# Half of the q projection of groups 3 to 7 in three fp32r passes, and a weight scaling moved from VectorE to GpSimd

**Trace summary.** How to read it: one execution, slowest core, us unless ns; L and a number is a source line. 1 busy time by engine, 2 the same in 40 slices (tenths; PEclk the granted TensorE clock), 3 DMA queues, 4 the chain that set the end, 5 groups by cost and what they waited for, 6 DMA issues and landing times.

```text
span 150.3 us, 2584 instructions; the slowest of 8 cores (149.5 to 150.3 us)
## 1 busy us (share of the span) xinstructions
PE 145.1 (97%) x716; PEld 107.8 (72%) x716; DVE 101.7 (68%) x322; ACT 98.3 (65%) x345; POOL 81.7 (54%) x83
## 2 busy tenths in 40 slices
PE   7999979999999999999999999999999999999992
PEld 7744336668578678957877887689768987776971
DVE  2375776354989598597969927991898497257832
ACT  3165232579966976997696779677967788763130
POOL 3033300363677785877777666665677568576100
PEclk9999999999999999999999999999999999999999
DMA  4999999488970595198079629304300520000002
GB/s 106 225 183 227 295 356 349 198 222 288 282 322 7 198 297 207 35 338 323 9 218 225 259 96 301 161 4 140 144 0 0 185 98 0 0 0 2 4 0 70
DMA packets 4958, 23.96 MB, mean 159 GB/s; under 512 B 560, under 2 KB 816, under 8 KB 2896
## 3 DMA queue, kind: packets, MB, share of 16 engines
q1 hardware_dynamic: 4896, 23.66, 50.5%
q10 hardware_dynamic: 48, 0.13, 0.3%
HBM read 23.53 MB, written 0.26 MB: 158 GB/s over the span
## 4 chain that ended last, share of the span: by engine, by line
PE 91%; DVE 5%; issue 1%; ACT 1%; POOL 0%; DVEq 0%; POOLq 0%
PE bank L342 18%; PE bank L327 17%; PE bank L444 5%; PE bank L483 5%; PE bank L410 5%; PE bank L479 5%; PE bank L363 4%; PE bank L365 4%; PE bank L295 4%; PE bank L469 3%; PE bank L306 3%; PE bank L524 2%; PE bank L283 2%; PE bank L392 2%; PE bank L417 2%; PE bank L459 1%
## 5 line engine op out<-in xcount | busy, mean ns | idle before, releaser
L1017 POOL TENSOR_TENSOR wo_lo<-wo_raw,wo_hi 128x512 fp32r<-128x512 f32 x32 | 40.4, 1276 | 11.8 <-ACT wo_hi L556 11.6
L327 PE MATMUL bank<-wq_raw,xT 128*128 128x512 f32 x64 | 30.2, 596 | 0.2
L342 PE MATMUL bank<-wkv_raw,xT 128*128 128x256 f32 x128 | 30.1, 379 | 0.0
L342 PEld LDWEIGHTS bank<-wkv_raw,xT 128*128 128x128 f32 x128 | 23.5, 190 | 3.2 <-issue 0.5
L556 ACT ACTIVATE wo_hi<-wo_raw 128x512 fp32r<-128x512 f32 x32 | 20.3, 639 | 0.0
L907 DVE CUSTOM_DVE_ANT_0 sc<-bank,cst 128x128 f32<-128x128 f32 x32 | 7.4, 287 | 18.0 <-PE bank L410 18.0
L995 POOL TENSOR_TENSOR rc_q<-rc_q,rs_q 128x512 f32<-128x512 f32 x8 | 12.9, 1607 | 11.6 <-DVE rs_q L825 11.6
L327 PEld LDWEIGHTS bank<-wq_raw,xT 128*128 128x128 f32 x64 | 11.0, 190 | 8.9 <-issue 8.5
L692 ACT ACTIVATE sc<-sc,scmin 128x128 f32<-128x128 f32 x32 | 12.5, 403 | 1.7 <-DVE scmin L907 1.7
L363 PE MATMUL bank<-wo_hi,o_r 128*128 128x512 f32 x28 | 13.5, 483 | 0.0
L604 ACT ACTIVATE es_q<-bank,nmax_q 128x128 f32<-128x128 f32 x32 | 11.3, 370 | 1.3 <-DVE rs_q L825 1.3
(11 more groups left out here) (125 smaller groups left out, 323.3 us busy)
## 6 DMA issues: line engine op xcount, KB each, us to landing
wq_raw<-wq_dram SPq DMA_DIRECT2D x8, 1024.0 KB, 10.3
wo_raw<-wo_dram SPq DMA_DIRECT2D x8, 1024.0 KB, 6.7
wkv_raw<-wkv_dram SPq DMA_DIRECT2D x8, 512.0 KB, 7.8
effT<-fwT_dram SPq DMA_DIRECT2D x4, 256.0 KB, 6.4
cst<-consts_dram SPq DMA_DIRECT2D x1, 512.0 KB, 15.1
x_ident<-x_own_dram SPq DMA_DIRECT2D x1, 320.0 KB, 4.4
x_ident<-x_past_dram SPq DMA_DIRECT2D x1, 256.0 KB, 7.4
mT<-mag_dram SPq DMA_DIRECT2D x1, 256.0 KB, 9.7
```

Of the source, the lines that this page charges most:

```text
L327: mm = pe.matmul(q_bank[:, :], xT[:, k, OWN, :], wq_raw[u % QBUF][:, k, :], start=first, stop=last)
L342: mm = pe.matmul(kv_made_in[:, t, :, :], xT[:, k, t, :], wkv_raw[u % KVBUF][:, k, :], start=k == 0, stop=k == KT - 1)
L1017: pool.tensor_tensor(wo_lo[g % OBUF][:, h, :], wo_raw[g % 2][:, h, :], wo_hi[g % OBUF][:, h, :].bitcast(F32), ALU.subtract).then_inc(wo_lo ...
```

**Starting point.**

| what | value |
|---|---|
| time, median of 3 runs | 152.99 us (152.44 to 153.82) |
| the profiled execution's own time | 152.39 us |
| its span on the slowest core | 150.3 us (149.5 to 150.3 over the cores) |
| granted TensorE clock | 0.999 to 1.0 on all cores |
| busy: TensorE, VectorE, ScalarE, GpSimd | 145.1, 101.7, 98.3, 81.7 us |
| chain that ended last, by engine | TensorE 91%, VectorE 5% |
| ScalarE copy wo_hi, 128x512 to fp32r, mean | 639 ns |
| GpSimd rest wo_lo, 128x512, mean | 1276 ns |

**Task.**

```python
x = x + 0.5 * ffn(layernorm(x))           # ffn: (x @ W.T + x @ A.T @ B.T) / column_norm(W + B @ A) * magnitude
x = x + attn(layernorm(x), Wq, Wk, Wv, Wo)
x = x + 0.5 * ffn(layernorm(x))

# attn: 32 heads of 128, 8 groups of k and v, window 64
q, k, v = h @ Wq, h @ Wk, h @ Wv
o_lin = gla_scan(softmax(q), softmax(k), v, log_sigmoid(k) / 16)   # S = S * exp(g_t) + k_t v_t ; o_t = q_t S
y = sliding_window_attn(rope(q), rope(k), v)
o = bf16(0.5 * y + 0.5 * o_lin) @ Wo
```

**Modification.** For u = 3 to 7 the first two of the four contraction steps of q(u) no longer run as one fp32 matmul each, but as three fp32r matmuls: hi by hi, hi by lo, lo by hi. ScalarE rounds Wq to `wq_hi`, one step (128x512) after split_wo(u, 2) and one after soften(u+1), for the group u+3; GpSimd subtracts to get `wq_lo`. xT is split once. There is one buffer of `wq_hi` and `wq_lo`. The scaling of effT (four multiplications) and the sum over its rows (three additions) go from VectorE, where they stood at the start of units 1 to 6, to GpSimd ahead of the units.

```diff
+SPLIT_FROM = 3
+SPLIT_K = KT // 2
             def project_q(u, parts):
                 for k in parts:
                     first, last = k == 0, k == KT - 1
-                    mm = pe.matmul(q_bank[:, :], xT[:, k, OWN, :], wq_raw[u % QBUF][:, k, :], start=first, stop=last)
-                if last:
-                    mm.then_inc(q_made, 1)
+                    if u < SPLIT_FROM or k >= SPLIT_K:
+                        mm = pe.matmul(q_bank[:, :], xT[:, k, OWN, :], wq_raw[u % QBUF][:, k, :], start=first, stop=last)
+                        continue
+                    pe.wait_ge(xT_lo_made, 1)
+                    pe.wait_ge(wq_lo_made, (u - SPLIT_FROM) * SPLIT_K + k + 1)
+                    pe.matmul(q_bank[:, :], xT_hi[:, k, :], wq_hi[:, k, :], start=first, stop=False)
+                    pe.matmul(q_bank[:, :], xT_hi[:, k, :], wq_lo[:, k, :], start=False, stop=False)
+                    mm = pe.matmul(q_bank[:, :], xT_lo[:, k, :], wq_hi[:, k, :], start=False, stop=last)
+                mm.then_inc(q_made if last else q_front_made, 1)
+            def round_wq(g, k):                                   # ScalarE
+                if not SPLIT_FROM <= g < KVH:
+                    return
+                act.wait_ge(wq_in[g % QBUF], 16 * (g // QBUF + 1))
+                act.wait_ge(q_front_made, g)
+                act.activation(wq_hi[:, k, :], wq_raw[g % QBUF][:, k, :], ACT.Copy).then_inc(wq_hi_made, 1)
...
+            act.wait_ge(xT_made[1], 2)
+            act.activation(xT_hi[:, :, :], xT[:, 0:SPLIT_K, OWN, :], ACT.Copy).then_inc(xT_hi_made, 1)
             exp_q(0)
...
                 if not last:
                     split_wo(u, 2)
+                    round_wq(u + 3, 0)
                     bend_gates(u + 1)
...
                 if not last:
                     soften(u + 1)
+                    round_wq(u + 3, 1)
...
             for u in range(UNITS):                                # VectorE
-                if 1 <= u <= KT:
-                    dve.wait_ge(ffn_made, 2)
-                    dve.tensor_tensor(effT[:, u - 1, :], effT[:, u - 1, :], colscale[:, :], ALU.mult)\
-                       .then_inc(eff_scaled, 1)
-                if KT < u < UNITS - 1:
-                    for a in ((1,), (2, 3))[u - KT - 1]:
...
-                        dve.tensor_tensor(colscale[:, :], effT[:, 0, :] if a == 1 else colscale[:, :], effT[:, a, :],
-                                          ALU.add).then_inc(eff_summed, 1)
...
+            def rest_wq(g, k):                                    # GpSimd
+                if not SPLIT_FROM <= g < KVH:
+                    return
+                pool.wait_ge(wq_hi_made, (g - SPLIT_FROM) * SPLIT_K + k + 1)
+                pool.tensor_tensor(wq_lo[:, k, :], wq_raw[g % QBUF][:, k, :], wq_hi[:, k, :].bitcast(F32),
+                                   ALU.subtract).then_inc(wq_lo_made, 1)
+            def scale_eff():
+                pool.wait_ge(ffn_made, 2)
+                pool.wait_ge(scale_made, 1)
+                pool.wait_ge(xn_made[1], 3)
+                for k in range(KT):
+                    pool.tensor_tensor(effT[:, k, :], effT[:, k, :], colscale[:, :], ALU.mult).then_inc(eff_scaled, 1)
+            def sum_eff():
+                pool.wait_ge(eff_scaled, KT)
+                pool.wait_ge(ffn_scaled, 2)
+                for a in range(1, KT):
...
+                    pool.tensor_tensor(colscale[:, :], effT[:, 0, :] if a == 1 else colscale[:, :], effT[:, a, :],
+                                       ALU.add).then_inc(eff_summed, 1)
+            scale_eff()
             rope_q(0)
             rope_k(0)
             scale_q(0)
             scale_k(0)
+            sum_eff()
+            pool.wait_ge(xT_hi_made, 1)
+            pool.tensor_tensor(xT_lo[:, :, :], xT[:, 0:SPLIT_K, OWN, :], xT_hi[:, :, :].bitcast(F32), ALU.subtract)\
+                .then_inc(xT_lo_made, 1)
             for u in range(UNITS):
                 if not last:
                     rope_q(u + 1)
                 if u >= 1:
                     widen_o(u - 1)
+                    rest_wq(u + 2, 1)
                 split_wo(u, 0)
                 split_wo(u, 1)
...
                     split_wo(u, 2)
                     scale_q(u + 1)
+                    rest_wq(u + 3, 0)
                     scale_k(u + 1)
                     split_wo(u, 3)
```

More of the change, by code:

```diff
@@ L100, in layer_program @@
         wq_raw = [sb(f"wq_raw{i}", [P, KT, QW]) for i in range(QBUF)]
+        wq_hi = sb("wq_hi", [P, SPLIT_K, QW], F32R)
+        wq_lo = sb("wq_lo", [P, SPLIT_K, QW], F32R)
+        xT_hi = sb("xT_hi", [P, SPLIT_K, P], F32R)
+        xT_lo = sb("xT_lo", [P, SPLIT_K, P], F32R)
         wkv_raw = [sb(f"wkv_raw{i}", [P, KT, 2 * D]) for i in range(KVBUF)]
@@ L165, in layer_program @@
         wo_hi_made, wo_lo_made = sem("wo_hi_made"), sem("wo_lo_made")
+        q_front_made, wq_hi_made, wq_lo_made = sem("q_front_made"), sem("wq_hi_made"), sem("wq_lo_made")
+        xT_hi_made, xT_lo_made = sem("xT_hi_made"), sem("xT_lo_made")
         tables_in, lora_in, mag_in, fw_in = (
@@ L887, in _ @@
                 last = u == UNITS - 1
-                if 1 <= u <= KT:
-                    dve.wait_ge(ffn_made, 2)
-                    dve.tensor_tensor(effT[:, u - 1, :], effT[:, u - 1, :], colscale[:, :], ALU.mult)\
-                       .then_inc(eff_scaled, 1)
-                if KT < u < UNITS - 1:
-                    for a in ((1,), (2, 3))[u - KT - 1]:
-                        dve.wait_ge(eff_scaled, KT)
-                        if a > 1:
-                            dve.wait_ge(eff_summed, a - 1)
-                        dve.tensor_tensor(colscale[:, :], effT[:, 0, :] if a == 1 else colscale[:, :], effT[:, a, :],
-                                          ALU.add).then_inc(eff_summed, 1)
                 copy_kr(u)
@@ L1018, in split_wo @@
                                    ALU.subtract).then_inc(wo_lo_made, 1)
+            def scale_eff():
[8 more added lines that the diff above has]
+                for a in range(1, KT):
+                    if a > 1:
+                        pool.wait_ge(eff_summed, a - 1)
+                    pool.tensor_tensor(colscale[:, :], effT[:, 0, :] if a == 1 else colscale[:, :], effT[:, a, :],
+                                       ALU.add).then_inc(eff_summed, 1)
             def widen_o(u, heads=slice(0, GRP), part=0):
```

**After the run.** Run time went up by 6.2%.

| | before | after |
|---|---|---|
| time, median | 152.72 us (6 runs) | 163.52 us (6 runs) |
| ratio | 1 | 1.0616 (95% interval 1.052 to 1.0713) |
| the profiled execution's own time | 152.39 us | 163.37 us |
| its span on the slowest core | 150.3 us | 161.6 us |
| spans of the other cores | 149.5 to 150.3 us | 154.4 to 160.7 us |

The change made the kernel about 6% slower. The ratios, here and in the experiments, leave out executions in which a die took longer at a lower clock or that lay over 1.5% above the fastest of their kernel (three of the six after); the medians do not.

A forecast was written before the change was run, and what follows sets the result against it. TensorE was taken to set the time, 145.1 of 150.3 us busy. Four units stalled 2 to 3.5 us, say 10, less 0.7 saved, gave about 9 us more: 162.0 us, range 156.5 to 166.5.

The forecast's parts named there:

- The load is later than the slot: Unit 3: ScalarE's rounding slot opens at 81.16 us, but wq(6), issued at 76.00, lands at 84.8 to 86.3; likewise units 0-2.
- TensorE's wait for the state copies: Unit 3: state ready at 86.5 to 88.0 us, needed at 84.17, so TensorE stands 2.4 to 3.9 us; four units about 10.
- The path from the landing to the end of the state copy: Unit 3, ScalarE: after the load come 0.64 us of rounding and 1.10 us from bend_gates to the state copy's end.
- The path from the copies to the unit's end: Stalled units: the landing sets the end and swallows saved matmul time; no size given for anything behind the state copies.
- The saving by three fp32r passes: q's front half: an fp32 step about 0.87 us, three passes 0.69; about 1.7 us over five units, 0.7 kept in units 4 and 5.
- loads that land in time: Strongest opposing case: Wq loads land ahead of the slot, only TensorE's 1.7 us count, time 151.3 us; no separate chance given.
- The scaling on GpSimd counts for nothing: VectorE's seven effT operations leave for GpSimd's fill; VectorE isn't the bound, so nothing counted; GpSimd's work fits roughly into idle time.

**Why the kernel became slower, as was forecast, and where the forecast missed.**

The forecast was 162 us (156.5 to 166.5), on the ground that the rounding of Wq makes ScalarE stand for a load. The measured median is 163.52 us against 152.72 us. The main cause of the loss is that wait: a bare wait of ScalarE for the landing of Wq at the same place, with no rounding, no rest and no split matmul, took the kernel to 1.061 of its time (1.050 to 1.072), as the whole change did (1.062, 1.052 to 1.071). With the change whole, but a third buffer for Wq and its loads one unit earlier, the kernel took 151.31 us, 0.993 of before; these buffers and loads without the change made no difference (0.9999). The clock of TensorE, which fell behind some of the waits, is a part of the loss that comes with them: with the third buffer it stayed at 0.999 to 1.0 on all cores.

Below, a unit is one of the kernel's 8 stages, one for each group of four heads; `state` is the tile that ScalarE copies late in each unit, behind the place of the rounding, and that TensorE then needs; G holds the next unit's summed gates.

- **The load is later than the slot: held.** The forecast read from unit 3 before that the slot for rounding opens 5.16 us behind the issue of the load (81.16 and 76.00 us), and that a load needs at least 8.8 us. After, ScalarE stood for Wq four times, 3.0 to 4.1 us each in units 0 to 3, 14.2 us in all, on the slowest core. In unit 4, where the forecast had the load land about in time, it did not wait.
- **TensorE's wait for the state copies: the place held, the size was too big.** The forecast was 2.4 to 3.9 us in unit 3 and 2 to 3.5 us in each of units 0 to 3, about 10 in all. The waits were 1.20, 2.65, 2.52 and 1.87 us, 8.2 in all. In units 1 and 2 the load took 9.45 and 9.31 us, and the waits lie in the forecast range. In units 0 and 3 it took 8.3 us, less than the lowest time that the forecast used (8.8 us), and the waits lie below the range. The path from the landing to the end of the state copy was sized about right: 1.62 us in unit 3, where 1.74 were forecast.
- **The path from the copies to the unit's end: a step was missing.** The forecast followed the wait only as far as the state copies. But the gates of the next unit, that the same ScalarE instructions make, come late too: the chain in unit 2 runs from the landing at 77.4 us over bend_gates, soften and the scan into G to the next unit's first transpose at 81.24 us. So units 1 and 2 grew by 3.22 and 3.09 us, not by TensorE's 2.65 and 2.52; over units 0 to 2 that is 1.5 us beyond the waits. The length of unit 2 is 2.98 us to the issue, 9.31 us of load and 3.85 us behind it, 16.14 us in place of 13.05.
- **TensorE's clock: not foreseen.** Behind its fourth wait the granted clock fell from full to half on the slowest core, 0.50 from 96.2 to 98.2 us. The Trainium skill, "TensorE: Matmul & The Clock Gate", section "What's actually happening", says that the gate knows only two rates, half and full. The 0.50 and 1.00 here agree with that. The end of unit 3 became 1.8 us longer, about 1.7 of it with the clock: cores at full clock took 3.55 us for the stretch that took 5.25 us here. With the bare wait alone the clock had a larger share, about 3.0 of the 10.3 us by which the slowest core's span grew. Units 0 to 3 grew by 11.6 us: 8.2 of waits, 1.5 of the path that the forecast left out and 1.8 at the end of unit 3. The forecast had about 10, all of it waits. So the total came near partly by luck: waits set too high stood in for two costs that were not foreseen.
- **The saving by three fp32r passes: about right for a unit, too big as a sum.** The forecast was 0.35 us a unit (two fp32 matmuls 1.73 us, six passes 1.38), 1.7 us in five, of which the two units without a wait would keep 0.7. The six passes took 1.48 us in unit 5 after, and units 4 and 5 got 0.31 and 0.30 us shorter, 0.6 together. With the wait taken away by the third buffer, only units 3 to 5 got shorter, by 0.3 us each: in units 1 and 2 TensorE then stands 0.21 us for the tile kg from VectorE, which the forecast had said isn't the bound. So the whole gain is 1.0 us, not the 1.7 us that the forecast gave for loads that land in time (151.3 us). That forecast and run nevertheless name the same time, 151.3 us, is luck of the starting point: 152.99 us for the forecast, 152.46 us beside the run.
- **The scaling on GpSimd counts for nothing: held.** That part alone gave 1.0028 of before, with an interval that holds 1 (0.9995 to 1.0061). The roundings and GpSimd's rests found room as well: with the third buffer they are all still there, and the kernel took 151.31 us.

How far the loss differs from core to core follows the same wait. On the four cores whose clock stayed at 1.00 in the profiled execution after, TensorE stood 3.6, 4.3, 6.9 and 9.3 us for state, and the spans were 154.4, 155.6, 157.8 and 160.7 us. The slowest core, 161.6 us, stood less than the last of these, 8.2 us, but had the fallen clock as well. Why a load lands later on one core than on another was not tried.

**What to carry to other kernels.**

Before an engine that works in order is given a wait for a load, compare the issue time of that load plus its time to landing with the slot of the new instruction, and then see what stands behind that slot in the engine's program. A buffer that was loaded well ahead of its old user can be far too late for a new one that stands earlier; here one more buffer and one earlier issue turned a loss of 6% into a gain of 0.7%. What a faster matmul saves counts only in those stages where the engine doesn't meet another wait right behind it.

**What the runs showed of the hardware that was not expected.**

Waits of a few microseconds can cost TensorE more than their length. In the profiled execution after, on core 7, the granted clock stayed at 1.00 behind waits of 1.20, 2.65 and 2.52 us, and fell to 0.50 behind one of 1.87 us, behind which the work to the unit's end took 1.8 us longer than before. On core 5 of the same execution the clock stayed at 1.00 throughout, with this wait of 3.55 us:

```profile
64.51 1.13 PE L493 MATMUL bank<-qg,state 128*128 128x256 f32 x4 [3.55 <-ACT state L737]
```

So the length of a wait alone didn't tell in these runs whether the clock would fall.
